# Output projection of a state-space mixer: one fp32 product replaced by three passes on split operands

## The diff under test

The weights `out_sb` are rounded by ScalarE into `out_hi` (`out_high`, two casts) and their low parts are made by GpSimd, in eight pieces, over the place of `out_sb`. The two halves of y are rounded by ScalarE (`yT_high`, four activations each) and their low parts made by VectorE, four operations each instead of one. The projection calls `mm3`.

```diff
@@ GpSimd
+            for n in range(2):
+                pool.wait_ge(H["out"], n + 1)
+                for q in range(4):
+                    part = slice(q * 512, (q + 1) * 512)
+                    nc.gpsimd.tensor_tensor(out_low[:, n, part], out_sb[:, n, part],
+                                            out_hi[:, n, part].bitcast(F32), ALU.subtract).then_inc(LO["out"], 1)
@@ TensorE
-                    i = mm(PS[:, 5, :], yT[:, n * 4 + c, :], out_sb[:, n, c * D:(c + 1) * D],
-                           start=(n == 0 and c == 0), stop=(n == 1 and c == 3))
+                    f, w = n * 4 + c, slice(c * D, (c + 1) * D)
+                    i = mm3(PS[:, 5, :], (yTh[:, f, :], yTl[:, f, :]), (out_hi[:, n, w], out_low[:, n, w]),
+                            start=(n == 0 and c == 0), stop=(n == 1 and c == 3))
...
-            pe.wait_ge(L["out"], 32)
+            pe.wait_ge(LO["out"], 8)
@@ ScalarE
+            def out_high(n):
+
+                act.wait_ge(L["out"], 32)
+                nc.scalar.copy(out_hi[:, n], out_sb[:, n]).then_inc(H["out"], 1)
+
+            def yT_high(n):
+                act.wait_ge(M["yT"], n + 1)
+                for c in range(4):
+                    f = n * 4 + c
+                    i = act_fn(yTh[:, f, :], PS[:, 3 + n, c * P:(c + 1) * P], ACT.Copy, scale=vec[:, V_SSM + f:V_SSM + f + 1])
+                i.then_inc(H["yT"], 1)
...
+            out_high(0)
             act.wait_ge(L["bc"], 64)
             act.wait_ge(M["bcT"], 1)
             m_pre(XC, PS[:, BC_BANK, 0:P]).then_inc(M["pre"], 1)
...
             m_exp(0)
             m_exp(1)
+            out_high(1)
             nc.scalar.preload_act_table_set("silu_and_others")
             m_pre_x(2)
...
-            for c in range(C_W1, C_W1 + 3):
-                chunk_high(c, free=KD)
+            chunk_high(C_W1, free=KD)
+            yT_high(0)
+            chunk_high(C_W1 + 1, free=KD)
+            yT_high(1)
+            chunk_high(C_W1 + 2, free=KD)
@@ VectorE
                 dve.wait_ge(M["yT"], n + 1)
-                V.tensor_tensor(yT[:, n * 4:(n + 1) * 4, :], PS[:, 3 + n, :].rearrange("p (c t) -> p c t", c=4),
-                                vec[:, V_SSM + n * 4:V_SSM + (n + 1) * 4].rearrange("p (c o) -> p c o", o=1).to_broadcast([P, 4, T]),
-                                ALU.mult).then_inc(M["yTs"], 1)
+                dve.wait_ge(H["yT"], n + 1)
+                for c in range(4):
+                    f = n * 4 + c
+                    i = V.scalar_tensor_tensor(out=yTl[:, f, :], in0=PS[:, 3 + n, c * P:(c + 1) * P], scalar=vec[:, V_SSM + f:V_SSM + f + 1],
+                                               in1=yTh[:, f, :].bitcast(F32), op0=ALU.mult, op1=ALU.subtract)
+                i.then_inc(M["yTs"], 1)
```

More of the change, by code:

```diff
@@ L213, in build @@
         with ExitStack() as scope:
-            out_sb = sb("out_sb", [P, 2, CHUNK], scope=scope)
+            with ExitStack() as raw:
+                out_sb = sb("out_sb", [P, 2, CHUNK], scope=raw)
+            out_low = sb("out_low", [P, 2, CHUNK], F32R, scope)
             zs = sb("zs", [P, DI], scope=scope)
@@ L225, in build @@
             ysq = sb("ysq", [P, DI], scope=scope)
-            yT = sb("yT", [P, XC, P], scope=scope)
+            yTh, yTl = sb("yTh", [P, XC, P], F32R, scope), sb("yTl", [P, XC, P], F32R, scope)
+            out_hi = sb("out_hi", [P, 2, CHUNK], F32R, scope)
         with ExitStack() as scope:
@@ L258, in build @@
         lo_ready = sem("lo_ready")
-        H = {n: sem("hi_" + n) for n in ("nT", "qk", "vo", "cT", "cx", "qT", "qp", "pT", "coT", "oT", "hT", "aT", "in",
+        H = {n: sem("hi_" + n) for n in ("nT", "qk", "vo", "cT", "cx", "qT", "qp", "pT", "coT", "oT", "hT", "aT", "in", "out", "yT",
                                          "v", "ap")}
-        LO = {n: sem("lo_" + n) for n in ("qk", "vo", "cT", "cx", "v", "in", "in1")}
+        LO = {n: sem("lo_" + n) for n in ("qk", "vo", "cT", "cx", "v", "in", "in1", "out")}
         s_out = sem("s_out")
```

## The program it belongs to

```python
def mamba2(x, in_proj_w, conv_w, conv_b, dt_bias, A_log, Dp, ssm_norm_w, out_proj_w):
    zxbcdt = x @ in_proj_w.T
    z, xBC, dt = jnp.split(zxbcdt, [D_INNER, D_INNER + CONV_DIM], axis=-1)
    ...                                # causal conv, silu, scan over time -> ys
    y = ys.transpose(1, 0, 2, 3) + Dp[None, None, :, None] * xh
    y = rmsnorm(y * silu(z), ssm_norm_w)
    return y @ out_proj_w.T            # 128 x 1024 times 1024 x 512
```

## Baseline

| what | value |
| --- | --- |
| measured time | 622.07 us (621.88 to 622.99) |
| the profiled execution's own time, and its span | 622.23 us, 620.5 us |
| TensorE, VectorE, ScalarE, GpSimd busy | 98%, 83%, 67%, 2% of the span |
| the chain that ended last, by engine | TensorE 88%, VectorE 6% |
| ScalarE ends the logarithm ahead of the first `m_pre` | 167.25 us |
| first product of B and C starts on TensorE | 175.26 us |
| one source matmul of the projection, from start to start in the chain | 0.86 us (two records of 0.43) |
| one pass of 512 columns on split operands, the same way | 0.23 us |
| VectorE, multiply and add of 128x122 from PSUM | 0.335 us each |
| last matmul of the projection, and first write of `mid` | starts at 194.3 us; 195.46 us |

### Its profile

One profiled execution on the slowest core, in us unless ns is written; L12 is line 12 of the kernel. 1 busy time (PEld: TensorE's weight loads), 2 busy tenths in 40 slices (PEclk: granted clock), 3 DMA queues, 4 the chain that ended last, 5 costly groups with the idle time before them and its releaser, 6 DMA issues.

```text
span 620.5 us, 9298 instructions
## 1 busy us (share of the span) xinstructions
PE 609.2 (98%) x3182; PEld 497.2 (80%) x3182; DVE 513.7 (83%) x732; ACT 418.7 (67%) x549; POOL 11.6 (2%) x24
## 2 busy tenths in 40 slices
PE   8999999999999999999999999999999999999997
PEld 7888998998985788888888888586766788888886
DVE  5776766566798999999999997898757999999996
ACT  4655544555465988888888886466465887887874
POOL 1000000000400000000000000000000000000000
PEclk9999999999999999999999999999999999999999
DMA  8562222201843899999999999776735799999990
GB/s 325 217 284 85 85 85 85 78 7 44 359 163 157 303 363 349 347 363 351 364 342 351 369 351 346 268 271 217 259 135 191 286 364 349 378 352 361 371 353 24
DMA packets 26661, 160.53 MB, mean 259 GB/s; under 512 B 3344, under 2 KB 3472, under 8 KB 10768
## 3 DMA queue, kind: packets, MB, share of 16 engines
q1 hardware_dynamic: 26496, 159.99, 68.9%
q10 hardware_dynamic: 144, 0.26, 0.1%
HBM read 159.97 MB, written 0.26 MB: 258 GB/s over the span
## 4 chain that ended last, share of the span: by engine, by line
PE 88%; DVE 6%; DMA 2%; ACT 2%; issue 2%; DVEq 0%; ACTq 0%
PE PS L454 23%; PE PS L456 22%; PE PS L455 22%; PE PS L933 4%; PE PS L832 2%; PE PS L542 2%; DVE ring_low L1467 2%; PE PS L870 2%; DMA spare<-in_mask 1%; PE PS L1008 1%; PE PS L705 1%; PE PS L906 1%; PE PS L567 1%; PE PS L559 1%; PE PS L773 1%
## 5 line engine op out<-in xcount | busy, mean ns | idle before, releaser
L1467 DVE TENSOR_TENSOR ring_low<-ring,high 128x2048 fp32r<-128x2048 f32 (+1 forms) x139 | 280.6, 2019 | 3.6 <-ACT high L1064 3.4
L1064 ACT CAST high<-ring 128x2048 fp32r<-128x2048 f32 (+1 forms) x137 | 232.7, 1702 | 7.3 <-PE PS L825 3.7
L454 PE MATMUL PS<-high,nTl 128*128 128x512 f32 x296 | 122.1, 412 | 0.6 <-DVE ring_low L1467 0.6
L456 PE MATMUL PS<-ring_low,nTh 128*128 128x512 f32 x296 | 116.1, 392 | 0.0
L455 PE MATMUL PS<-high,nTh 128*128 128x512 f32 x296 | 115.7, 391 | 0.0
L454 PE MATMUL PS<-high,hTl 128*128 128x512 f32 x182 | 71.1, 390 | 0.0
L456 PE MATMUL PS<-ring_low,hTh 128*128 128x512 f32 x182 | 71.0, 390 | 0.0
L455 PE MATMUL PS<-high,hTh 128*128 128x512 f32 x182 | 70.8, 389 | 0.0
L456 PEld LDWEIGHTS PS<-ring_low,nTh 128*128 128x128 f32 x296 | 55.5, 188 | 12.4
L454 PEld LDWEIGHTS PS<-high,nTl 128*128 128x128 f32 x296 | 55.7, 188 | 10.5 <-issue 0.5
L455 PEld LDWEIGHTS PS<-high,nTh 128*128 128x128 f32 x296 | 55.9, 189 | 9.7
(11 more groups left out here) (293 smaller groups left out, 999.1 us busy)
## 6 DMA issues: line engine op xcount, KB each, us to landing
ring<-in_w SPq DMA_DIRECT2D x64, 1024.0 KB, 4.8
ring<-in_gu SPq DMA_DIRECT2D x33, 1024.0 KB, 6.9
ring<-in_dn SPq DMA_DIRECT2D x33, 512.0 KB, 6.8
ring<-in_wq SPq DMA_DIRECT2D x8, 1024.0 KB, 4.9
ring<-in_wo SPq DMA_DIRECT2D x8, 1024.0 KB, 4.8
qk_sb<-in_qk SPq DMA_DIRECT2D x8, 640.0 KB, 4.0
vo_sb<-in_vo SPq DMA_DIRECT2D x8, 640.0 KB, 3.9
ring<-in_in_w SPq DMA_DIRECT2D x4, 1024.0 KB, 8.8
```

What stands on the lines that cost most here:

```text
L454: mm(dst, sl, mh, start=start, stop=False, **kw)
L456: return mm(dst, sh, ml, start=False, stop=stop, **kw)
L1064: nc.scalar.copy(high[:, c % HIGHS, 0:n], ring[:, c % SLOTS, 0:n]).then_inc(hi_ready, 1)
L1467: return V.tensor_tensor(dst, src, hi.bitcast(F32), ALU.subtract)
```

## Forecast, written ahead of the run

The prediction took the mixer as one dependent chain through TensorE, VectorE and ScalarE, its losses kept by the expert stage behind it. It summed 622.1 + 9 (weights) + 4 (split of y) = 635 us, range 630.0 to 638.5 us.

## Measured

The edit cost 2.5% of the run time.

The changed kernel takes 637.65 us, median of 4 runs (637.23 to 639.11), against 622.12 us before: ratio 1.025, 95% interval 1.0234 to 1.0266, so 15.5 us or 2.5% slower. The profiled execution took 637.39 us, with a span of 635.7 us.

The account below looks back on a forecast made before the run.

Parts of the forecast that it names:

- The weights cost about 9 us: Before the convolution, ScalarE's first weight cast waits for the `out_sb` loads; two casts of about 1.9 us; about 9 us lost.
- The split of y costs 4 us: Four ScalarE activations, then four VectorE operations replacing one: 2.3 us per half; last split ends some 4 us later.
- Eight matmuls of 0.86 us become 24 passes of 0.23 us, 6.9 us down to 5.5: In the output projection, shorter passes gain 1.4 us on TensorE, of which only the first half is exposed.
- At the end `mid` waits for VectorE's two chunk subtractions, not for TensorE: At the projection's end, the subtractions, 4.48 us behind the last `yT`, release `mid`, so the second half's gain is not exposed.
- GpSimd has its low parts ready long before, and VectorE slowed beside it could add 1 to 2 us: GpSimd's low parts of the weights delay nothing; VectorE slowed beside GpSimd could add 1 to 2 us to the sum.
- Slack in the expert stage could take some back: Behind the mixer, TensorE stays full so losses should stay; an earlier landing or slack there could take 3 us off.

## Review

### Why the prediction held, and what it missed

The main cause of the measured 15.5 us is that the rounding of the projection's weights stands in ScalarE's program ahead of the convolution, on which the whole mixer hangs: there it waits 7.3 us for a load that has not landed and then takes 3.8 us for two casts. With the casts moved behind the silu of the first half of z, and every operation of the change kept, the kernel took 627.83 us instead of 637.65. Two smaller parts stand behind it: the split of y, and a clock that falls when TensorE idles.

- **The weights cost about 9 us.** The prediction said that ScalarE would meet the wait near 167.25 us, resume with the first term of the convolution near 176.0 us, and end the silu of B and C near 184 us. The trace has 175.58 us and 182.83 us, in an execution that reached the stage 0.75 us earlier. Counted from the issue of the loads, the product of B and C starts 8.4 us late. The wait alone, added to the kernel before, cost 5.1 us. Wait and both casts together cost 10.1 us: the product of B and C came 8.2 us late, and z passes at the lower clock added 1.5 us. Right in mechanism and nearly in size.
- **The split of y costs 4 us.** In the changed kernel with TensorE held at its upper clock by throwaway matmuls, `mid` came 23.6 us behind the product of B and C, against 20.2 us in the kernel before: 3.4 us. Right in mechanism and somewhat too high: four ScalarE activations took 1.14 us where 1.6 was reckoned from two in 0.81 us, and four VectorE operations 1.13 us where 1.4 was.
- **Eight matmuls of 0.86 us become 24 passes of 0.23 us, 6.9 us down to 5.5.** This step failed. The first nine passes started about 0.43 us apart, and so did most of the second half, since the granted clock stood at 0.50. From its first pass to `mid` the projection took 12.6 us, against 8.3 us before. With throwaway matmuls in TensorE's gaps, so that the clock stayed at 1.00, this stretch took 9.9 us, the stretch from the product of B and C to the projection 13.7 us instead of 15.3, and the changed kernel 633.47 us instead of 637.65: 4.2 us that the sum had no term for. The prediction had TensorE waiting for the late silu and priced only the wait.
- **At the end `mid` waits for VectorE's two chunk subtractions, not for TensorE.** This failed in the profiled run of the changed kernel. The subtractions ended at 210.4 us, the last pass let go of `mid` 0.35 us later. At the upper clock it was true again: with the throwaway matmuls the subtractions ran from 202.35 us for 4.49 us, and `mid` began at 206.75 us with no wait.
- **GpSimd has its low parts ready long before, and VectorE slowed beside it could add 1 to 2 us.** The first is right: they ended near 185.8 us, the projection started at 198.15 us. The second did not come. One VectorE operation of 128x512 took 1.48 us beside GpSimd instead of 0.54, but when the wait and both casts were added to the kernel before, with no GpSimd work on the weights, the product of B and C came 22.80 us behind the issue of the loads, against 22.99 us in the changed kernel. VectorE's slowing cost time only with the casts late, when GpSimd worked into the y stage: there `mid` was 4.0 us late at the upper clock, not 3.4.
- **Slack in the expert stage could take some back.** It took none: `mid` was 16.0 us late, the span 15.2 us longer, and 0.75 us of the difference is the earlier start.

By the stages, with the throwaway matmuls to tell the clock apart, the 16.0 us of `mid` are 8.3 us up to the product of B and C, 3.4 us for the split of y, and 4.3 us of clock. By the measured times, the place of the casts is 7.3 us (633.47 less 626.22: casts in front and casts late, both with throwaway matmuls, and the second with VectorE slowed by GpSimd); the clock is 4.2 us (637.65 less 633.47); and the split of y, with what the passes give back, is 4.1 us (626.22 less 622.1, the time of the kernel before in the other comparisons): 15.6 us. In the prediction's terms the first and third were 13 us and came to 11.4 us; the clock was 0 and came to 4.2 us. So 637.65 us is 2.65 us above the 635.0 us, by a missing term of 4.2 us less an excess of 1.6 us. That it still lies inside the range of 630.0 to 638.5 us is partly luck: two errors partly cancel, and the upper margin had been argued from VectorE beside GpSimd. The share of the clock depends on what else idles. In the kernel before with only the wait added it fell too, but while the last x projections ran, and the z passes lost nothing to it.

One thing stays open: a load that comes in time without moving the casts. Issuing it ahead of two ring chunks cut the wait to 3.4 us in the profiled run and the median time to 630.66 us, but the runs spread over 7.8 us.

### What to carry to other kernels

An engine that works in order turns a wait into a barrier for all that stands behind it: before you put work into "idle time", look up when its input lands and what the next instruction on that engine releases. Here the same two casts cost 7 to 10 us more in one place than some 12 us later in the program, where the product of B and C came on time. When a change makes TensorE idle, price its next matmuls at the lower clock as well as at the upper one: three passes at the lower clock took 1.28 us, more than the 0.86 us of the one fp32 product at the upper clock that they replace. No run shows the fp32 projection at the lower clock.

### What the runs showed of the hardware

A TensorE gap of 2.4 us, 195.8 to 198.15 us, was followed by passes at a granted clock of 0.50. After a later gap of 1.9 us the first four passes still ran 0.23 us apart, and the clock fell at about 207.1 us with TensorE busy since 206.03 us: a fall can come behind the gap and in the middle of work. Throwaway matmuls of 128 columns in the gaps kept it at 1.00.

VectorE beside GpSimd: in the kernel with late casts, 128x512 with both operands in SBUF took 1.64 us instead of 0.69 us, while the operation before it, with one operand in PSUM, took 0.68 us as ever. In the changed kernel a 128x512 subtract and scale with one SBUF tensor as its input took 1.48 us instead of 0.54 us. The Trainium skill, "GPSIMD Engine Reference", section "Specifications", has SBUF interfaces shared with VectorE, and contention with its instructions that have two SBUF inputs or run in a 2-port mode. The first pair agrees; that the 1.48 us is the 2-port case, no run here shows.
